# Gated attention: the next batch's closing in three parts, and the step behind the softplus a round later

### What does this kernel compute?

```python
# end of the block before: x = layernorm(x + sum over the two chosen experts of weight * output)
x = _layernorm(x + _L0_ffn_ref(x, ...))

def _L1_attn_ref(x, Wq, Wk, Wv, Wg, Wa, ba, Wo, gn_w, gn_b):     # 16 heads of 64
    q, k = silu(x @ Wq), silu(x @ Wk); v = x @ Wv
    log_alpha = -softplus(x @ Wa + ba)
    cum = cumsum(log_alpha, axis=1)
    decay = exp(where(causal, cum_i - cum_j, -inf))
    o = ((q @ k.T) * decay) @ v
    o = (o - mean) / sqrt(var + EPS)                              # per position, over heads and width
    o = o * gn_w + gn_b
    return (o * sigmoid(x @ Wg)) @ Wo
x = _layernorm(x + _L1_attn_ref(x, ...))
```

### What was edited?

The closing of batches 1 to 3 keeps its instructions, and is cut into `close_step`: the weighted sum in round 0, 4 or 8, statistics and reciprocal root in the next round, the normalisation in the one after; the turning of the batch follows two rounds later than before. `d_sp` moves from the end of the round with `d_z` to the middle of the round behind it. Batch 1's logits move from round 2 to round 4 and its sums from round 4 to round 5; for batches 2 and 3 both rounds stay. The weight splits are spread: one each in rounds 0 and 1, two in round 2, one in round 3, where two, two and one were made in rounds 0 to 2. Ahead of the rounds, two of the four value tiles come behind the cumulative sums.

```diff
@@ -236,6 +236,9 @@
         xh_D, xl_D = ([W0_low[:, 2048 + (2 * i + j) * S:2048 + (2 * i + j + 1) * S] for j in range(2)] for i in range(2))
         Q, K, V_, GATE = range(4)
         D_SPLITS = [(V_, 0), (Q, 0), (K, 0), (GATE, 0), (V_, 1), (Q, 1), (K, 1), (GATE, 1)]
+        SPLITS_AT = {0: (3,), 1: (4,), 2: (5, 6), 3: (7,)}
+        ALPHA_AT = (4, 2, 2)
+        SUMS_AT = (5, 4, 4)
         wqE, wkE, wvE, woE = (W0[:, i * 512:(i + 1) * 512] for i in range(4))
 
         ctxT = sb("ctxT", [P, NB * C])
@@ -872,9 +875,11 @@
                 loaded(pe, "D", DMA_COUNT["D"])
                 turn_x(PC)
                 d_alpha(0)
-                for t in range(NT):
+                for t in (0, 1):
                     d_v(0, 0, t)
                 d_sums(0)
+                for t in (2, 3):
+                    d_v(0, 0, t)
                 d_proj(0, 0)
                 d_proj(0, 1)
                 d_decays(0)
@@ -905,7 +910,7 @@
                         d_mean((g - 7) // 4, 1)
                     if g >= 16:
                         tail(PD + b - 2, s + 8)
-                    if g in (1, 5, 9):
+                    if g in (3, 7, 11):
                         turn_x(PC + g // 4 + 1)
                     if g < 32:
                         if b:
@@ -914,9 +919,9 @@
                             d_v(b, 1, 2 * s - 4)
                             d_v(b, 1, 2 * s - 3)
                         if b + 1 < NB:
-                            if s == 2:
+                            if s == ALPHA_AT[b]:
                                 d_alpha(b + 1)
-                            if s == 4:
+                            if s == SUMS_AT[b]:
                                 d_sums(b + 1)
                             if s in (6, 7):
                                 d_v(b + 1, 0, 2 * s - 12)
@@ -1673,6 +1678,22 @@
 
             def close_x(m_, b):
 
+                close_sum(m_, b)
+                ln_stats(res)
+                ln_apply(res, x_all[:, 4 * b:4 * b + 4, :]).then_inc(x_ready, 1)
+
+            def close_step(m_, b, part):
+
+                if part == 0:
+                    close_sum(m_, b)
+                elif part == 1:
+                    ln_stats(res)
+                    ln_rstd()
+                elif part == 2:
+                    ln_apply(res, x_all[:, 4 * b:4 * b + 4, :], rstd=False).then_inc(x_ready, 1)
+
+            def close_sum(m_, b):
+
                 x = x_all[:, 4 * b:4 * b + 4, :]
                 w = per_pair(wk, m_, b)
                 dve.wait_ge(x_ready, m_["w0"] + b)
@@ -1686,8 +1707,6 @@
                         dve.wait_ge(sem("M_cb"), m_["b0"] + b + 1)
                     else:
                         link(i)
-                ln_stats(res)
-                ln_apply(res, x).then_inc(x_ready, 1)
 
 
             def d_split_x(b):
@@ -1849,7 +1868,9 @@
                     if g < 32:
                         d_at(g)
                         d_kd(g)
-                    for i in range(3 + 2 * g, min(5 + 2 * g, len(D_SPLITS))):
+                        if b + 1 < NB and s == ALPHA_AT[b] + 1:
+                            d_sp(b + 1)
+                    for i in SPLITS_AT.get(g, ()):
                         d_split_w(i)
                     if s == 5 and b + 1 < NB:
                         d_split_x(b + 1)
@@ -1863,16 +1884,15 @@
                         d_gated((g - 9) // 4, (0, 1, 2, 3))
                     if g >= 16:
                         tail(PD + b - 2, s + 8)
-                    if g in (0, 4, 8):
-                        close_x(MOE[2], g // 4 + 1)
+                    if g < 12:
+                        close_step(MOE[2], g // 4 + 1, g % 4)
                     if g < 32:
                         if b:
                             tail(PD + b - 1, s)
                         if b + 1 < NB:
-                            if s == 2:
+                            if s == ALPHA_AT[b]:
                                 d_z(b + 1)
-                                d_sp(b + 1)
-                            if s == 4:
+                            if s == SUMS_AT[b]:
                                 d_lsel(b + 1)
                     if s in (3, 7) and g >= 7:
                         d_gate((g - 7) // 4)
```

### Where does the old version spend its time?

One profiled execution on the slowest core, in us unless ns is written; L12 is line 12 of the kernel. 1 busy time (PEld: TensorE's weight loads), 2 busy tenths in 40 slices (PEclk: granted clock), 3 DMA queues, 4 the chain that ended last, 5 costly groups with the idle time before them and its releaser, 6 DMA issues.

```text
span 1558.1 us, 22556 instructions
## 1 busy us (share of the span) xinstructions
PE 1278.9 (82%) x6903; PEld 740.6 (48%) x6934; DVE 829.2 (53%) x2634; ACT 834.6 (54%) x1893; POOL 492.1 (32%) x463
## 2 busy tenths in 40 slices
PE   5999999999999997977655957788889887787552
PEld 2434434443343335544424954566666664444342
DVE  3543454354443436467742347676677766466535
ACT  4777677667767734545322535465465663344122
POOL 2555455545545521221433430010111010221332
PEclk9999999999999999998786988899999998898676
DMA  7235322220000000000025841000000000000053
GB/s 214 56 73 86 62 56 56 56 79 1 1 1 1 1 1 0 1 1 1 14 95 152 244 125 41 1 2 1 1 1 1 1 2 1 28 1 1 21 150 107
DMA packets 77700, 67.55 MB, mean 43 GB/s; under 512 B 5040, under 2 KB 68656, under 8 KB 77328
## 3 DMA queue, kind: packets, MB, share of 16 engines
q1 hardware_dynamic: 73488, 57.69, 15.1%
q0 software_dynamic: 3520, 7.27, 1.3%
q10 hardware_dynamic: 576, 1.16, 0.2%
HBM read 37.69 MB, written 28.41 MB: 42 GB/s over the span
## 4 chain that ended last, share of the span: by engine, by line
PE 65%; DVE 17%; issue 7%; ACT 6%; SPq 2%; DMA 1%; POOL 1%; ACTq 0%; POOLq 0%; DVEq 0%
PE bank L551 8%; PE bank L533 7%; PE bank L541 7%; PE bank L480 6%; PE bank L656 3%; PE bank L523 3%; PE bank L613 3%; PE bank L721 3%; PE bank L627 3%; PE bank L729 2%; PE bank L859 2%; PE bank L827 2%; PE bank L642 2%; DVE work L1391 2%; PE bank L816 1%
## 5 line engine op out<-in xcount | busy, mean ns | idle before, releaser
L1915 POOL TENSOR_TENSOR work<-work 128x512 f32<-128x512 f32 x256 | 266.1, 1040 | 271.5 <-DVE work L1399 271.5
L997 ACT ACTIVATE work<-bank,work 128x512 f32<-128x512 f32 x256 | 176.5, 689 | 116.9 <-DVE work L1391 116.9
L1391 DVE TENSOR_REDUCE work<-bank 128x1 f32<-128x512 f32 x256 | 176.5, 690 | 77.7 <-PE bank L533 77.4
L541 PEld LDWEIGHTS bank<-cst,work 128*128 128x128 f32 x1024 | 110.5, 140 | 163.8 <-issue 105.0
L541 PE MATMUL bank<-cst,work 128*128 128x128 f32 x1024 | 159.7, 283 | 6.3 <-ACT work L1005 6.0
L1399 DVE RECIPROCAL work<-work 128x1 f32<-128x1 f32 x256 | 41.9, 164 | 223.1 <-ACT work L997 222.7
L1005 ACT ACTIVATE work<-bank 128x512 f32<-128x512 f32 x256 | 152.6, 597 | 0.5 <-PE bank L541 0.5
L533 PE MATMUL bank<-work 64*128 64x512 f32 x512 | 144.5, 641 | 3.4 <-ACT work L997 3.4
L1993 POOL TENSOR_TENSOR work<-work 128x512 f32<-128x512 f32 x32 | 40.8, 1275 | 329.1 <-PE bank L859 288.2
L551 PE MATMUL bank<-work 128*64 128x512 f32 x512 | 137.4, 617 | 0.7 <-ACT work L1005 0.7
L1955 POOL TENSOR_TENSOR work<-work 128x1232 f32<-128x1232 f32 (+1 forms) x32 | 55.5, 1734 | 254.6 <-DVE work L1472 254.6
(11 more groups left out here) (241 smaller groups left out, 2429.8 us busy)
## 6 DMA issues: line engine op xcount, KB each, us to landing
xs<-gat SPq DMA_DIRECT2D x18, 1040.0 KB, 11.4
W<-in_w SPq DMA_DIRECT2D x30, 322.0 KB, 3.2
W<-in_w SPq DMA_DIRECT2D x23, 193.0 KB, 2.3
work<-xs SPq DMA_DIRECT2D x62, 65.0 KB, 3.0
gat<-yt SPq DMA_DIRECT2D x12, 256.0 KB, 3.1
work<-in_w SPq DMA_DIRECT2D x9, 322.0 KB
W<-in_v SPq DMA_DIRECT2D x1, 2048.0 KB, 11.3
x_ext<-in_x SPq DMA_DIRECT2D x4, 256.0 KB, 8.4
```

Of the source, the lines that this page charges most:

```text
L541: m = nc.tensor.transpose(out[:, k * P:(k + 1) * P], pA[u % 5][:, k * P:(k + 1) * P], ident)
L997: A(pA[u % 5], bank[u % 3][:, :], ACT.Exp, bias=nmax[:, u % 8:u % 8 + 1], accum_out=rsum[0][:, u % 8:u % 8 + 1]).then_inc(sem("a_e"), 1)
L1391: V.tensor_reduce(nmax[:, u % 8:u % 8 + 1], bank[u % 3][:, :], AX, ALU.max, negate=True)\
L1915: G.tensor_tensor(pA[u % 5], pA[u % 5], rsum[1][:, u % 8:u % 8 + 1].to_broadcast([P, S]), ALU.mult)\
```

### What were the times without the change?

| what | value |
|---|---|
| median of three runs | 1575.19 us (1573.14 to 1575.98) |
| the profiled execution, its own time | 1560.23 us |
| its span | 1558.1 us |
| granted TensorE clock, mean | 0.923 |
| TensorE busy | 1278.9 us (82%) |
| VectorE busy | 829.2 us (53%) |
| ScalarE busy | 834.6 us (54%) |

### What was expected?

TensorE was taken to set the gated attention's pace, with VectorE holding it up in three of nine rounds; 23.0 us exposed less 8.8 given back is 14.2, taken as 12 us: 1563 us, range 1557 to 1570.

### Did it help?

About level: a run takes 0.31% less time than it did.

The changed kernel takes 1569.37 us (median of 7, 1568.46 to 1571.5) against 1574.94 us of the kernel before (median of 7, 1573.14 to 1575.98): ratio 0.9969, 95% interval 0.9960 to 0.9979. The gain is 4.9 us by the ratio, where 12 us were forecast.

A forecast was written before the change was run, and what follows sets the result against it.

The forecast's parts named there:

- The wait behind the softplus: VectorE stands 1.89 us behind the softplus in each of three rounds; reading it a round later saves 5.7 us in all.
- The closing of batch 2: TensorE's 7.4 us wait in round 4 falls by 3.4 us; 4.0 stay, as round 5's decay-sum split follows the second part.
- the waits forecast for the second parts of the other two closings: Waits left behind statistics and reciprocal root: 1.6 us in round 1 (one weight split), about 3.2 us in round 9 (gating).
- The closings of batches 1 and 3: TensorE's waits of 6.0 us in round 0 and 3.9 in round 8 shrink, winning 4.4 and 0.7 us.
- The value tiles ahead of the rounds: Ahead of round 0, earlier decay sums gain under 1 us, because the later value tiles then wait for their banks.
- the forecast's net 14.2 us: Over the first nine rounds' waits and the softplus waits: 23.0 us exposed, 8.8 us given back in rounds 1, 5 and 9.

### Why the gain was less than half of the forecast

The main cause of the outcome: cutting the closing of a batch's expert output into three parts (weighted sum, statistics with reciprocal root, normalisation) is the whole gain, and it is about 5 us. With the three parts put back into one block and all else of the change kept, the kernel took 1573.08 us, ratio 0.9997 (0.9986 to 1.0007) to the kernel before, and the gated attention, from batch 0's closing to its last statistics, was 5.44 us longer. The gain stayed under the forecast of 12 us because one of its terms, 5.7 us behind the softplus, came to nothing, and another, 3.4 us for the closing of batch 2, came to 1.5 us in the more favourable of two comparisons.

**The wait behind the softplus: forecast 5.7 us, measured none.** The prediction saw VectorE stand 1.89 us for the softplus in each of three rounds and took the wait to be gone once its reader came a round later. The step that failed: it priced the moved reader's own wait, and not the wait of the instruction behind it in the same list. With that step moved alone the kernel took 1575.35 us, ratio 1.0001, and the three rounds stayed at 12.16 to 12.28 us. ScalarE runs the softplus and the next round's tanh in one list, with a table load of 1.28 us before the logarithm and one behind it; VectorE's silu, next in its own list, needs that tanh. VectorE's waits for the softplus and for the tanh together were 14.4 us before and 14.7 us with the step moved. That the table loads are the cost is shown by taking them away: with a tanh in the logarithm's place for batches 1 to 3 the three rounds that hold a softplus fell by 3.8, 1.5 and 1.5 us, and the time to 1561.82 us. The Trainium skill, page "ScalarE: Activation LUTs", section "Rules for kernel authors", advises to group functions by table set before switching; the run without these loads agrees, with the 6.8 us that the three rounds gave back. For batch 1 the change only moved the softplus: round 2 got 3.15 us shorter, and round 4 holds the 3.8 us.

**The closing of batch 2: forecast 3.4 us won, measured 1.5 won or 2.3 lost, by the kernel it is compared with.** The prediction saw that the second part (statistics and reciprocal root, 3.5 us) would meet the split of the decay sums in round 5, and that TensorE's wait there would fall from 7.4 to about 4.0 us. It did, to 3.9 us; the waits forecast for the second parts of the other two closings, 1.6 and 3.2 us, were 1.6 and 3.0. What failed is the step from wait to time: the fall of a wait was booked as time won, without the other waits that the new order brings and without the slower products behind a wait. Against the kernel before, rounds 4 and 5 together grew by 2.4 us (27.89 to 30.26), now with batch 1's softplus in round 4; without that softplus' table loads they are 1.5 us shorter than before (26.36). Against the kernel with the block put back, in which the decay sums have moved a round away from the block, they are 2.3 us longer.

With the second part in round 6 instead, round 5 of the changed kernel falls from 16.10 to 10.70 us: 5.4 us for a part of 3.5. Of these 2.9 us are waits of TensorE (4.4 against 1.5 us) and 2.4 us slower products (its 75 products are busy for 11.73 us against 9.29). TensorE's first products behind the wait show it, and behind them the first product after a wait of round 9 (start us, us, instruction, idle before it and its releaser):

```profile
1020.45 0.77 PE L819 MATMUL bank<-W_low 128*128 128x512 f32 x1 [3.87 <-DVE work L1385]
1021.01 0.63 PE L820 MATMUL bank<-W_low 128*128 128x512 f32 x1
1021.44 0.63 PE L821 MATMUL bank<-W_low 128*128 128x512 f32 x1
...
1069.30 0.47 PE L819 MATMUL bank<-W_low 128*128 128x512 f32 x1 [3.02 <-DVE work L1755]
1069.61 0.40 PE L820 MATMUL bank<-W_low 128*128 128x512 f32 x1
1069.85 0.40 PE L821 MATMUL bank<-W_low 128*128 128x512 f32 x1
```

The same three products take 0.77, 0.63 and 0.63 us in round 5, and 0.47, 0.40 and 0.40 us in round 9, where the clock stayed at 1.00. In these stretches of round 5 the granted clock (PEclk) fell to a mean of 0.54 behind the wait, so largely to the lower of its two levels (1.2 of 2.4 GHz), and was back at 1.00 from 1027 us on:

```profile
core 0: us, PE busy (x) PEld busy (x) DVE busy (x) ACT busy (x) POOL busy (x), PEclk, DMA share, GB/s
1014.00:1020.00 6.00, 2.58 (x24) 1.93 (x20) 5.29 (x26) 0.60 (x1) 1.26 (x1) 0.97 0.00 0
1020.00:1027.00 7.00, 6.05 (x26) 3.49 (x28) 4.42 (x10) 3.06 (x8) 0.00 (x0) 0.54 0.01 2
1027.00:1031.00 4.00, 4.00 (x37) 3.35 (x36) 2.54 (x4) 1.63 (x5) 0.42 (x1) 1.00 0.00 0
```

With the second part in round 6 the wait for the split was 0.40 us, the clock stayed at 1.00, and the kernel took 1564.98 us, ratio 0.9946 (0.9923 to 0.9970). That interval overlaps the changed kernel's (0.9960 to 0.9979); in the traces the gated attention is 3.45 us shorter.

**The closings of batches 1 and 3: forecast 4.4 and 0.7 us, measured 5.5 and 2.3 against the block put back, 1.8 and 4.4 against the kernel before.** The mechanism was right: the second part costs less than the block, and the waits behind it were forecast well. For batch 3 the term was too small, because it counted the wait and not the products behind it. Round 8, which ends with the weighted sum, came down from 15.87 to 9.20 us: 3.9 us less waiting of TensorE, and 2.8 us less busy time for the same 63 products (10.31 us at a clock of 0.78, 7.50 us at 1.00). The next round, where the second part meets the gating, rose by 2.3 us. For batch 1 the two comparisons differ so much that these runs give its term no firm size.

**The value tiles ahead of the rounds: forecast a gain of under 1 us, measured a loss of 0.7 or more.** Two of batch 0's four value tiles were moved behind its cumulative sums. With them in their old order the input of the first state came 0.69 us earlier than in the changed kernel's trace; the old order took 28.78 to 28.87 us in three traces, the changed one 29.56 to 30.33 us in five. Behind the sums, two tiles wait for banks, and ScalarE has to copy them before it loads a table; in the old order that load lies in a pause. The kernel's time was too close to tell (1568.41 against 1569.37 us).

The sum, against the block put back: the forecast's net 14.2 us, less 5.7 for the softplus, less 5.7 for batch 2 (from 3.4 won to 2.3 lost), and 1.1 and 1.6 more for batches 1 and 3, gives 5.5 us; the measured ratio gives 4.9 us. The rest of the change, the closing in one block, moves the time by nothing that these runs can tell, though single stretches grew by up to 3.6 us or shrank by up to 3.2 us. The forecast also went from 14.2 down to 12 us because not all of an idle microsecond shortens a round. In round 8 the runs show the opposite: there the round lost more than its wait.

### What carries over to other kernels?

Before a wait is booked as a gain, look for the next instruction in the same list and what it waits for: if the engine that was waited for also feeds that one, moving the reader moves the wait. When a block is cut and spread, check each piece against what stands behind it in its new place; here 3.5 us cost 5.4 us ahead of a step that holds a bank of the pacing engine, and 1.7 us a round later. A wait of the pacing engine is not its price, which is read from the rounds' length with the granted clock beside it.

### What did the runs show of the hardware that was not expected?

A switch of ScalarE's table cost 1.29 us from the start of the load to the start of the next activation (1004.75 to 1006.05, 1006.32 to 1007.61), with nothing else between. The Trainium skill, page "ScalarE: Activation LUTs", section "What ACT_TABLE_LOAD costs", has 1.28 us for the load and about 1.38 us of drain, 2.66 us in all, for each switch. The load agrees; the drain is not in this trace, and the measurement decides: two switches make 2.6 us of the 3.1 us between the exponential and the tanh.

A short wait of TensorE can be followed by a lower granted clock, and need not be. Behind the 3.87 us in round 5 the mean was 0.54 for the next 7 us, and products of 0.40 us took 0.63 us; with that wait at 0.40 us the clock was 1.00 over the same round (1014 to 1025 us of that trace). Behind a wait of 2.92 us, in the run that turned batch 2 in round 8, it was 0.50 from 1049 to 1055 us. Behind one of 3.02 us in round 9 of the changed kernel it stayed at 1.00. What decides between the two, these runs do not show.
